# A fused graph-network layer: node product and edge product in stationary blocks of 64 columns

**Profiler page.** One profiled execution on the slowest core, in us unless ns is written; L12 is line 12 of the kernel. 1 busy time (PEld: TensorE's weight loads), 2 busy tenths in 40 slices (PEclk: granted clock), 3 DMA queues, 4 the chain that ended last, 5 costly groups with the idle time before them and its releaser, 6 DMA issues. The chain is left out here.

```text
span 889.7 us, 24737 instructions
## 1 busy us (share of the span) xinstructions
PE 795.1 (89%) x6433; PEld 667.6 (75%) x6434; DVE 785.9 (88%) x1346; ACT 685.6 (77%) x1669; POOL 486.3 (55%) x472
## 2 busy tenths in 40 slices
PE   1456889999999999999999999999999999999884
PEld 1244678878888788888888888888878888887774
DVE  8878999999999999999999999999999999999653
ACT  0026668888888888888888888888888888888665
POOL 7976686657457546645744754754664564540000
PEclk9988999999999999999999999999999999999998
DMA  2224698878888888777887888887877887885451
GB/s 60 92 76 130 160 185 181 198 170 174 183 181 190 175 170 193 173 172 178 179 182 175 174 182 172 182 177 175 193 175 163 190 173 174 177 178 98 89 103 37
DMA packets 290124, 142.14 MB, mean 160 GB/s; under 512 B 267807, under 2 KB 267935, under 8 KB 290083
## 3 DMA queue, kind: packets, MB, share of 16 engines
q1 hardware_dynamic: 222820, 103.15, 53.2%
q0 software_dynamic: 16464, 25.72, 13.6%
q10 hardware_dynamic: 50800, 12.80, 6.3%
HBM read 114.67 MB, written 26.89 MB: 159 GB/s over the span
## 5 line engine op out<-in xcount | busy, mean ns | idle before, releaser
L498 POOL DMA_INDIRECT XA<-in_x,idx x392 | 435.9, 1112 | 296.4 <-DMA idx<-in_src 184.7
L889 PE MATMUL pT<-RM,MM 128*128 128x192 f32 x784 | 199.0, 336 | 9.2 <-DVE Z L781 9.2
L890 PE MATMUL pT<-RF,MU 128*128 128x192 f32 x784 | 193.4, 329 | 0.0
L929 PE MATMUL pY<-WN,shared 128*128 128x64 f32 x784 | 156.3, 281 | 32.2 <-ACT shared L1003 31.4
L798 DVE TENSOR_TENSOR_SCAN MM<-EM,MM,pQ 128x512 f32<-128x512 bf16 x98 | 125.4, 1280 | 49.6 <-ACT SQ L1010 32.2
L929 PEld LDWEIGHTS pY<-WN,shared 128*128 128x128 f32 x784 | 118.4, 191 | 46.0 <-ACT shared L1003 44.6
L930 PE MATMUL pY<-WN,shared 128*128 128x64 f32 x784 | 151.6, 275 | 0.0
L889 PEld LDWEIGHTS pT<-RM,MM 128*128 128x128 f32 x784 | 134.9, 192 | 10.3 <-issue 10.2
L890 PEld LDWEIGHTS pT<-RF,MU 128*128 128x128 f32 x784 | 139.7, 192 | 0.0
L803 DVE TENSOR_TENSOR_SCAN SS<-EM,SS,SQ 128x512 f32<-128x512 bf16 x98 | 123.4, 1259 | 0.0
L930 PEld LDWEIGHTS pY<-WN,shared 128*128 128x128 f32 x784 | 119.0, 192 | 0.0
(11 more groups left out here) (214 smaller groups left out, 1188.7 us busy)
## 6 DMA issues: line engine op xcount, KB each, us to landing
EM<-mask_scratch SPq DMA_DIRECT2D x98, 512.0 KB, 4.2
win_all<-row_scratch SPq DMA_DIRECT2D x784, 29.8 KB
row_scratch<-R SPq DMA_DIRECT2D x98, 136.0 KB, 5.6
XT<-in_edge_attr POOLq DMA_DIRECT2D x49, 256.0 KB, 6.0
shared_x<-in_x SPq DMA_DIRECT2D x48, 256.0 KB
out<-shared ACTq DMA_DIRECT2D x48, 256.0 KB
XA<-in_x,idx POOLq DMA_INDIRECT x392
idx<-in_src SPq DMA_DIRECT2D x25, 8.0 KB, 1.7
```

What stands on the lines that cost most here:

```text
L498: pool.indirect_dma_start(out=XA[t.slot][:, k, :], out_offset=None, in_=x[:, :], in_offset=bass.IndirectOffsetOnAxis(ap=idx[:, t.slot, k:k ...
L889: mm(o, MM[t.slot][:, at], RM[:, :, :].rearrange("p a b -> p (a b)"), start=(k % (K // 2) == 0), stop=False)
L890: mm(o, MU[t.slot][:, at], RF[:, :, :].rearrange("p a b -> p (a b)"), start=False, stop=False)
L929: mm(o, XNT[n.slot][:, 0, q, :], WN1[:, :], start=(q == 0), stop=False)
```

**Old kernel.**

| | before |
|---|---|
| median of 3 runs | 891.32 us |
| the profiled execution's own time | 891.71 us |
| its span | 889.7 us |
| TensorE matmul busy | 795.1 us (89%) |
| TensorE weight load busy | 667.6 us (75%) |
| VectorE busy | 785.9 us (88%) |
| ScalarE busy | 685.6 us (77%) |
| GpSimd busy | 486.3 us (55%) |
| edge product L889, L890, busy | 199.0 + 193.4 us |
| node product L929, L930, busy | 156.3 + 151.6 us |

**Computes.**

```python
e = edge_attr @ W_e + b_e
m = concatenate([x[dst], x[src], e], -1) @ W_pre + b_pre
s1, s2 = segment_sum(m, dst), segment_sum(m * m, dst)
mean = s1 / degc[:, None]
std = sqrt(relu(s2 / degc[:, None] - mean * mean) + EPS)
mx, mn = segment_max(m, dst), segment_min(m, dst)       # 0 where a node has no edge
aggr = concatenate([mean, std, mx, mn], -1)
out = concatenate([x, aggr, aggr * (log_deg / avg_log), aggr * (avg_log / log_deg)], -1)
return layernorm(x + (out @ W_post + b_post) @ W_lin + b_lin)
```

**Change tried.** For the edge product, its bias and the node product, each matmul with 128 stationary columns becomes two with 64 stationary columns, one that writes output partitions 0 to 63 and one that writes 64 to 127. The moving operand is the same for both halves, so it is passed twice. The order is by product, and within a product the two halves in turn. The waits and signals stay where they were.

```diff
-                            o, at = T[:, k, 0:3 * F], slice(k * P, (k + 1) * P)
-                            mm(o, MM[t.slot][:, at], RM[:, :, :].rearrange("p a b -> p (a b)"), start=(k % (K // 2) == 0), stop=False)
-                            mm(o, MU[t.slot][:, at], RF[:, :, :].rearrange("p a b -> p (a b)"), start=False, stop=False)
+                            for of, w in ((MM, RM), (MU, RF)):
+                                for at in (0, HALF):
+                                    mm(T[at:at + HALF, k, 0:3 * F], of[t.slot][:, k * P + at:k * P + at + HALF], w[:, :, :].rearrange("p a b -> p (a b)"),
+                                       start=(k % (K // 2) == 0 and of is MM), stop=False)
                         for k in range(K):
-                            last = mm(T[:, k, 0:3 * F], ones_b[:, 0:P], bias3[:, 0:3, :].rearrange("p a b -> p (a b)"), start=False,
-                                      stop=(k % (K // 2) == K // 2 - 1))
+                            for at in (0, HALF):
+                                last = mm(T[at:at + HALF, k, 0:3 * F], ones_b[:, 0:HALF], bias3[:, 0:3, :].rearrange("p a b -> p (a b)"), start=False,
+                                          stop=(k % (K // 2) == K // 2 - 1))
...
                         for q in range(K):
-                            o = pY[:, q * F:(q + 1) * F]
-                            mm(o, XNT[n.slot][:, 0, q, :], WN1[:, :], start=(q == 0), stop=False)
-                            last = mm(o, XNT[n.slot][:, 1, q, :], WN2[:, :], start=False, stop=(q == K - 1))
+                            for u, w in ((0, WN1), (1, WN2)):
+                                for at in (0, HALF):
+                                    last = mm(pY[at:at + HALF, q * F:(q + 1) * F], XNT[n.slot][:, u, q, at:at + HALF], w[:, :],
+                                              start=(q == 0 and u == 0), stop=(q == K - 1 and u == 1))
```

**Forecast.** A ring of VectorE and ScalarE was taken to bound the middle, TensorE's own ring only the last steps. Gains there of 2.5, 2.5 and 0.8 us sum to 5.8 us, giving 885.5 us, range 880.5 to 892.

**Outcome.** Change in run time: -0.58%.

The changed kernel takes 887.73 us (median of 8 runs, 886.84 to 889.09), the kernel before 893.2 us in the 8 runs beside it (890.58 to 894.82). The ratio is 0.9942 with a 95% interval of 0.9931 to 0.9954: 5.2 us faster (0.0058 x 893.2), from 4.1 to 6.2.

A forecast was written before the change was run, and what follows sets the result against it.

The forecast's parts named there:

- Sign, place and mechanism: Whole kernel: faster by over 0.5% (chance 0.62), gained in the last steps, by a shorter node product whose neighbouring halves overlap.
- The node product shrinks from 1.83 us to about 1.0: Node product on TensorE: 32 half-width records overlap like the picks, at 0.031 us a record, saving 0.83 us.
- The edge product gains nothing: Edge product and bias: it streams 192 columns, so overlapped halves keep its 2.75 us and the bias its 0.4.
- In the middle the 0.85 us turn into waiting: Middle, some 85 steps: the node product's saving, forecast as 0.83 us, becomes waiting of TensorE, gain zero.
- In the last steps TensorE's ring is the longest: Last steps, scans gone: node product, edge product, transposes, copy, node product set the pace; 5.8 us gained.
- three steps gain 0.83 us each: Last steps with the edge product, 7.33 us long: three gain 0.83 us each, 2.5 us together.
- five gain 0.5: Last steps without the edge product, 4.20 us long: about five gain perhaps 0.5 us each, 2.5 us, bounded by VectorE's scaling.
- the last product 0.8: End of the last steps: the last product gains another 0.8 us.
- The way to slower: Edge product in 90 steps: partly overlapping halves make it 2.5 us longer, 0.8 beyond slack; about 960 us; slower had chance 0.10.

**Why the prediction was right, and where a step of it missed.**

The forecast was 885.5 us, 5.8 us faster than the 891.32 known then, with a range of 880.5 to 892. Measured were 887.73 us and, as a ratio to the kernel before in the same runs, 0.9942, which is 5.2 us. Sign, place and mechanism held. That the size came so close is in part luck: in the two traces the last steps, where all of the gain was forecast, are only 3.3 us shorter.

The main cause: the node product is 0.85 us shorter (0.98 instead of 1.83), and only in the last steps is it on the path that sets the time. With the halves put in only after step 91 the kernel kept a ratio of 0.9953 (0.9938 to 0.9967), about 4.2 of the 5.2 us. With the halves everywhere else and not there, it was 1.0026 (1.0013 to 1.0039), no gain but a loss of some 2.3 us that is not explained.

- *The node product shrinks from 1.83 us to about 1.0, because neighbouring halves overlap as in the picks.* Right: 0.98 us, and the order is what gives it. With the same 64-column halves ordered so that all of the lower ones come first, 32 records start over more than 1.6 us and the kernel's ratio was 0.9994 (0.9979 to 1.0008). The Trainium skill, in "TensorEngine Tiling (Array Packing)", Key Properties, says that tiles of the array can load weights and multiply in parallel; the pair of orders agrees with it.
- *The edge product gains nothing.* Right: its blocks stay 0.32 us apart, and with the edge product and bias alone in halves the ratio was 1.0011 (0.9991 to 1.003). What was not foreseen is that it still has a part in the result: TensorE loses 0.1 to 0.2 us in a step where products in halves and products at full width follow each other. With the node product alone in halves, steps with the edge product took 6.62 us near the end, with both in halves 6.45. The same page of the Trainium skill says under Key Properties that a change of the tiling mode drains the engine; the lost time is in keeping with it, but that it is a drain no trace shows.
- *In the middle the 0.85 us turn into waiting.* Right: TensorE's wait ahead of the node product grew from 0.31 to 0.86 us, and a wait of 0.27 us for VectorE's scaled rows came ahead of the transposes. Together that is 0.82 us more. The 85 steps of the middle took 686.24 us before and 686.06 after. The ring of waits that sets the step is VectorE's sum, ScalarE's list down to its square, and VectorE's scan.
- *In the last steps TensorE's ring is the longest: three steps gain 0.83 us each, five gain 0.5, the last product 0.8.* The mechanism was right, the terms were mis-sized, and their errors cancel only in part: the forecast sum was 5.8 us, the trace has 3.3. Two steps with the edge product gained 0.88 us each, 7.33 to 6.45. The third lost instead: its transposes come 9.49 us after the ones before it and not 8.16, since ScalarE's copy still gated its node product and TensorE's clock then fell to half, about 1.6 us. Steps without the edge product gained 0.52 us, but there are seven of them, 3.6 us; three of those were held up, two of them by loads for certain, and gave back 1.6. Neither the clock nor the loads stood in the forecast; without these two the last part would be some 6.5 us shorter (an estimate: 3.34 + 1.6 + 1.6). The last stretch gained 0.88. The sum in the profiled pair is +1.33 - 1.77 - 2.02 - 0.88 = -3.34 us.
- *The way to slower, halves of 192 columns that overlap only partly,* did not come up: eight edge products in halves take 2.6 us, as at full width.

What stays open is the rest of the measured gain. The last part is 3.3 to 3.6 us shorter in the two traces of the changed kernel, against 5.2 and 6.2 us by the ratios of the medians. Part of the first gap is which executions were profiled: that of the kernel before was 1.5 us under its median, that of the changed kernel 0.4 over its own. The shortest executions are 3.7 us apart (890.58 and 886.84), and 4.2 when both were run again (889.73 and 885.51). Between executions the first 140 us vary by up to 3.8 us (the third batch of transposes started at 136.2 to 140.0 us over eight traces), of which 2.6 are left 85 steps later. Part of that is the loads of windows: between 112 and 128 us VectorE waited 0.7 us for them in the trace that was earliest, with halves only up to step 91, and 4.0 and 4.2 us in two of the later ones, with the halves of the node product apart and with the edge product alone in halves; but in the latest, with halves only after step 91, it waited 1.6, so this is not all. It may also be why the parts do not add up, which no run tested: halves up to step 91 alone 1.0026, after it alone 0.9953, both 0.9942 and again 0.9931.

The node product alone in halves, at 0.9988 (0.9973 to 1.0003), fell short of the change, though by the account above it should bring most of the gain. Passages between widths, some 0.2 us in three or four steps that count, explain only part of that. In its trace the undisturbed steps without the edge product are as short as the changed kernel's, 3.67 us. Late loads took back 3.6 us there and a half clock behind the longest of these waits 0.7, against 1.6 and 1.6 in the changed kernel. Without both its last part would be about 53.2 us, 6 shorter than the 59.2 of the kernel before (an estimate from its steps: 8.00 + 6.63 + 6.62 + 7 x 3.67 + 6.23). So the node product carries the gain in the trace; how often late loads take it back in other executions, one trace does not say.

**What to carry to other kernels.**

In this kernel products in f32 of 64 moving columns with 128 stationary ones took nearly half the time (0.98 us instead of 1.83 for eight) once the two halves of the output partitions were written in turn, neighbours always on different halves. Products of 192 moving columns gained nothing by themselves, but a change of width between neighbours cost 0.1 to 0.2 us. So try the halves in turn where few columns move, and keep neighbours in the same width. Ask first which ring sets the step: here TensorE, the busiest engine at 97% in the middle, had slack (its transposes had ended by 454.05 us and ScalarE copied them from 454.94), and 74 us less work on it bought 5. Where the fill and drain of a software pipeline have another bottleneck than its middle, count their steps separately, and look at which loads the longer steps were hiding.

**What the runs showed of the hardware that was not expected.**

- The granted clock fell to half, 1.2 GHz, for about 3 us between 826 and 834 us in four of eight traces: the two of the changed kernel, the one with halves only after step 91, and the one with the edge product alone in halves. It did not in the kernel before, nor with the node product alone in halves, nor with halves everywhere but there, nor with the halves of the node product apart. TensorE had waited 1.98 us just before in three of the four and 1.33 us in the one with the edge product alone in halves, but it also waited 1.98 us, and kept the full clock, with the node product alone in halves; so that wait alone does not explain it. In all four the edge product behind the wait was in halves, in three of the four others it was at full width; whether that matters no run tested. The clock fell again at 870 to 872 us with the node product alone in halves (behind a wait of 3.46 us) and at 872 to 874 us with halves only after step 91 (behind 1.76 us), and from 56 to 60 us, where TensorE had been idle from 52 to 56 us, it was at 0.50 in all eight traces. The cause of the falls after short waits is open.
- A passage between 128 and 64 stationary columns cost TensorE 0.1 us here: 0.32 us instead of 0.22 from full width to halves, and from halves to full width 1.09 us for a node product that else takes 0.98.
- The order of the halves decided: a record every 0.03 us where neighbours write different halves of the output partitions, every 0.05 us where they write the same half, and every 0.11 us at full width, all with 64 moving columns in f32.
